# Depthwise convolution on row shifts stacked through a DRAM scratch, with GpSimd making the normalised image

## What was changed

X1 is now evicted by ScalarE with a bias that already subtracts the group mean, worked out ahead from the statistics of x (`x1_shift`, `x1_group_mean`, `channel_means`, `centring_bias`), into an image with zero borders. SyncE writes each padded image to a scratch in DRAM and reads it back three times, shifted by a row each time, into 3 x 32 partitions by 4 groups of channels. All nine taps are then f32 matmuls over 96 rows of these stacks with 32 output channels each, twelve per half image, into the four quarters of a bank's partitions. The high and low parts, the centring pass and VectorE's taps are gone. The statistics of X1 and X2 are sums and sums of squares that VectorE accumulates; VectorE makes every X2 and GpSimd makes every Y. The group mean left out of X1 comes back in `bias2`.

```diff
-        X1 = sb("X1", [128, B, N])
-        xc = sb("xc", [128, 3, PH, PW])
-        xh = sb("xh", [128, 2, PH, PW], F32R)
-        xl = sb("xl", [128, 2, PH, PW], F32R)
-        acc = sb("acc", [128, 2, N])
...
+        X1 = sb("X1", [128, B, PH, PW])
+        shared = sb("shared", [128, STACKS * CGS * WIDE])
+        stack = shared[0:STACK, :].rearrange("p (s g n) -> p s g n", s=STACKS, g=CGS)
...
             sp.dma_start(lat[:, :], late).then_inc(late_loaded, 16)
+            def write_padded(b):
+                sp.wait_ge(x1_ready, 2 * b + 2)
+                if b == 0:
+                    sp.wait_ge(pads_set, 2)
+                sp.dma_start(scratch[b], X1[:, b, :, :].rearrange("p h w -> p (h w)")).then_inc(written[b], 16)
+            def read_shifted(b):
+                sp.wait_ge(written[b], 16)
+                if b >= STACKS:
+                    sp.wait_ge(conv_done, 2 * (b - STACKS) + 2)
+                for k in range(KS):
+                    sp.dma_start(stack[k * CG:(k + 1) * CG, b % STACKS, :, :],
+                                 scratch[b, :, k * PW:k * PW + WIDE].rearrange("(g c) n -> c g n", g=CGS)
+                                 ).then_inc(stacked[b], 16)
+            write_padded(0)
+            for b in range(1, 5):
+                write_padded(b)
+                read_shifted(b - 1)
+            for b in range(5, B):
+                write_padded(b)
+            for b in range(4, B):
+                read_shifted(b)
             for b in STORES:
...
+            def channel_means(g):
                 lo, hi = X_GROUPS[g]
-                dve.wait_ge(bias0_done, g + 1)
-                nc.vector.tensor_copy(bias0[:, lo:hi], ps_bias0[:, lo:hi]).then_inc(bias0_ready, 1)
+                dve.wait_ge(shift_done, g + 1)
+                nc.vector.tensor_tensor(x1_mean[:, lo:hi], ps_shift[:, lo + hi:2 * hi], x_stat[:, lo:hi, 0],
+                                        ALU.add).then_inc(x1_mean_ready, 1)
+                nc.vector.tensor_copy(bias0[:, lo:hi], ps_shift[:, 2 * lo:lo + hi]).then_inc(bias0_ready, 1)
+            def centring_bias(g):
+                lo, hi = X_GROUPS[g]
+                dve.wait_ge(gmean_done, g + 1)
+                dve.wait_ge(bias0_ready, g + 1)
+                nc.vector.tensor_tensor(x1_bias[:, lo:hi], bias0[:, lo:hi], ps_gmean[:, lo:hi],
+                                        ALU.subtract).then_inc(x1_bias_ready, 1)
+                nc.vector.tensor_copy(x1_gmean[:, lo:hi], ps_gmean[:, lo:hi]).then_inc(gmean_ready, 1)
...
+            def x1_squares(b):
+                dve.wait_ge(x1_ready, 2 * b + 2)
+                nc.vector.scalar_tensor_tensor(rows(Y[:, b, :]), inner(b), 1.0, inner(b), ALU.mult, ALU.mult,
+                                               accum_out=x1_sq[:, b:b + 1]).then_inc(x1_sq_ready, 1)
...
+            x1_squares(0)
+            centring_bias(2)
+            l0_weights(4)
+            x1_squares(1)
+            taps = CGS * KS
+            nc.vector.tensor_tensor(dw_stack[:, :, :],
+                                    vec[0:STACK, V_DW:V_DW + taps].unsqueeze(2).to_broadcast([STACK, taps, CG]),
+                                    vec[0:STACK, V_PICK:V_PICK + CG].unsqueeze(1).to_broadcast([STACK, taps, CG]),
+                                    ALU.mult).then_inc(dw_stack_ready, 1)
+            channel_means(3)
+            l0_weights(5)
+            x1_variances(0)
+            x1_squares(2)
+            centring_bias(3)
+            l0_weights(6)
+            x1_squares(3)
+            l0_weights(7)
+            x1_variances(1)
+            for b in range(4, 6):
+                x1_squares(b)
...
-                nc.vector.scalar_tensor_tensor(X2[:, b, :], hid2[:, b % 2, :], mask2[:, b:b + 1], X1[:, b, :], ALU.mult,
-                                               ALU.add).then_inc(x2_late, 1)
...
+                nc.vector.scalar_tensor_tensor(rows(X2[:, b, :]), rows(hid2[:, b % 2, :]), mask2[:, b:b + 1], inner(b),
+                                               ALU.mult, ALU.add, accum_out=x2_sums[:, b, 0:1]).then_inc(x2_ready, 1)
+                dve.wait_ge(x2_ready, b + 1)
+                nc.vector.scalar_tensor_tensor(Y[:, b, :], X2[:, b, :], 1.0, X2[:, b, :], ALU.mult, ALU.mult,
+                                               accum_out=x2_sums[:, b, 1:2]).then_inc(x2_sums_ready, 1)
+            def x2_variances(b):
+                dve.wait_ge(x2_stat_done, b + 1)
+                at = 416 + 2 * b
+                nc.vector.tensor_scalar(x2_nm[:, b:b + 1], ps_small[:, at:at + 1], -1.0, None,
+                                        ALU.mult).then_inc(x2_nm_ready, 1)
+                dve.wait_ge(x2_nm_ready, b + 1)
+                after(step(nc.vector.scalar_tensor_tensor(x2_var[:, b:b + 1], x2_nm[:, b:b + 1], ps_small[:, at:at + 1],
+                                                          ps_small[:, at + 1:at + 2], ALU.mult, ALU.add)))
+                nc.vector.tensor_scalar(x2_ve[:, b:b + 1], x2_var[:, b:b + 1], 0.0, EPS, ALU.max,
+                                        ALU.add).then_inc(x2_ve_ready, 1)
...
+            pw_weights(0)
+            x1_variances(2)
+            x1_squares(6)
+            for b in range(B):
+                if b >= 1:
+                    x2_variances(b - 1)
+                if b + 1 < B:
+                    pw_weights(b + 1)
+                if b == 0:
+                    x1_squares(7)
+                if b == 1:
+                    x1_variances(3)
+                second(b)
+            x2_variances(B - 1)
...
+            def x1_shift(g):
...
+                nc.tensor.matmul(ps_shift[:, 2 * lo:2 * hi], l0_t[:, :], nmr_u[:, 2 * lo:2 * hi], start=True,
+                                 stop=True).then_inc(shift_done, 1)
+            def x1_group_mean(g):
+                lo, hi = X_GROUPS[g]
+                pe.wait_ge(x1_mean_ready, g + 1)
+                if g >= 1:
+                    pe.wait_ge(gmean_ready, g)
+                if g == 3:
+                    pe.wait_ge(x1_ve_ready, 1)
+                nc.tensor.matmul(ps_gmean[:, lo:hi], gavg, x1_mean[:, lo:hi], start=True,
+                                 stop=True).then_inc(gmean_done, 1)
...
+                for h in range(2):
+                    if b >= 1:
+                        pe.wait_ge(x1_ready, 2 * (b - 1) + h + 1)
+                    nc.tensor.matmul(ps_mix[h][:, 0:HALF], l0_b[:, b % 2, :], half(X[:, b, :], h),
+                                     start=True, stop=True).then_inc(l0_done, 1)
...
+            def x2_stats(b):
+                pe.wait_ge(x2_sums_ready, b + 1)
...
+                    pe.wait_ge(x2_ve_ready, b)
+                nc.tensor.matmul(ps_small[:, 416 + 2 * b:418 + 2 * b], gavg_n[:, :], x2_sums[:, b, :], start=True,
+                                 stop=True).then_inc(x2_stat_done, 1)
...
+            def depthwise(b, h):
+                if h == 0:
+                    pe.wait_ge(stacked[b], 16 * KS)
+                if b == 0:
+                    pe.wait_ge(dw_stack_ready, 1)
+                else:
+                    pe.wait_ge(hid_ready, 2 * (b - 1) + h + 1)
+                for kw in range(KS):
+                    for g in range(CGS):
+                        window = stack[:, b % STACKS, g, :].rearrange("p (h w) -> p h w", w=PW)
+                        ins = nc.tensor.matmul(ps_conv[h][g * CG:(g + 1) * CG, 0:HALF], dw_stack[:, g * KS + kw, :],
+                                               window[:, h * HR:(h + 1) * HR, kw:kw + W],
+                                               start=(kw == 0), stop=(kw == KS - 1))
+                ins.then_inc(conv_done, 1)
...
+            x1_shift(0)
...
             routed(0)
+            x1_group_mean(0)
             keep_clock(ps_conv[0], HALF)
...
+            x1_shift(1)
+            x_stats(2)
+            keep_clock(ps_conv[0], HALF)
+            x1_group_mean(1)
+            routed(1)
+            routed(2)
+            x1_shift(2)
+            x_stats(3)
+            routed(3)
+            x1_group_mean(2)
+            routed(4)
+            x1_shift(3)
+            x1_stats(0)
+            x1_group_mean(3)
+            routed(5)
+            routed(6)
+            routed(7)
+            for b in range(B):
+                depthwise(b, 0)
+                if b >= 1:
+                    pointwise(b - 1)
+                if b >= 2:
+                    x2_stats(b - 2)
+                depthwise(b, 1)
+                if b <= 2:
+                    x1_stats(b + 1)
+                if b >= 3:
+                    gram(b - 3)
+                if b >= 2:
+                    turn(b - 2)
             pointwise(7)
-            group_stats(11)
-            gram(2)
-            turn(3)
-            gram(3)
-            turn(4)
-            group_stats(12)
-            gram(4)
-            turn(5)
+            x2_stats(6)
+            gram(5)
             turn(6)
-            gram(5)
+            gram(6)
+            x2_stats(7)
```

(175 more changed lines are left out.)

415 lines of the change are left out of this document (109 added, 306 removed).

## The program it belongs to

```python
x = x + L0(gn(x))            # a routed 1x1 convolution; the sum is X1 in the kernel
# L1, on gn(X1):
h = depthwise_3x3(gn(x), dw_w, pad=1) + dw_b
h = relu(bn1(h))
h = where(max|h| per image and channel < 4.0, 0, h)
h = conv_1x1(h, pw_w) + pw_b
h = relu(bn2(h))
h = where(max|h| per image and channel < 0.001, 0, h)
x = x + h                    # X2 in the kernel
# L2, on Y = gn(X2): covariance of Y over all pixels of all images,
# 10 Newton steps on it, and a whitening matrix applied to Y
x = x + whiten_rotate(gn(x)) # X3
# L3: attention by rows and columns on gn(X3)
x = x + attention(gn(x))
```

## The kernel as it stood

| | us |
|---|---|
| median of 3 runs (163.96 to 165.11) | 164.4 |
| the profiled execution: own time | 166.04 |
| the profiled execution: span of the trace | 164.3 |
| TensorE matmul busy | 132.7 (81%) |
| VectorE busy | 122.1 (74%) |
| GpSimd busy | 114.4 (70%) |
| TensorE weight load busy | 109.2 (66%) |
| ScalarE busy | 77.4 (47%) |
| chain that ended last, share of the span | PE 34%, POOL 26%, DVE 24%, issue 9%, ACT 3%, DMA 2% |

### Profiler output for the unedited kernel

One profiled execution on the slowest core, in us unless ns is written; L12 is line 12 of the kernel. 1 busy time (PEld: TensorE's weight loads), 2 busy tenths in 40 slices (PEclk: granted clock), 3 DMA queues, 4 the chain that ended last, 5 costly groups with the idle time before them and its releaser, 6 DMA issues.

```text
span 164.3 us, 2382 instructions
## 1 busy us (share of the span) xinstructions
PE 132.7 (81%) x710; PEld 109.2 (66%) x710; DVE 122.1 (74%) x336; ACT 77.4 (47%) x173; POOL 114.4 (70%) x211
## 2 busy tenths in 40 slices
PE   0897786898895799979968979859999899987730
PEld 0665586688794699969956659658777677745410
DVE  3997913989696976995699764454665898788993
ACT  4702510264909296395775874332322594543420
POOL 2633878396899999979977838899800736495960
PEclk9999978999999569999996999995999999999985
DMA  3970000000000000000000000000000000000346
GB/s 129 333 291 0 0 2 0 4 0 0 0 2 0 4 0 0 0 0 6 0 0 0 0 0 4 2 0 0 0 0 6 0 2 0 0 0 4 144 173 258
DMA packets 2749, 5.60 MB, mean 34 GB/s; under 512 B 432, under 2 KB 432, under 8 KB 2736
## 3 DMA queue, kind: packets, MB, share of 16 engines
q1 hardware_dynamic: 2736, 5.45, 9.1%
HBM read 3.09 MB, written 2.36 MB: 33 GB/s over the span
## 4 chain that ended last, share of the span: by engine, by line
PE 34%; POOL 26%; DVE 24%; issue 9%; ACT 3%; DMA 2%; SPq 0%; POOLq 0%; DVEq 0%; ACTq 0%
PE bank L824 7%; PE bank L913 6%; PE bank L1020 5%; DVE X L755 5%; POOL xl L1333 4%; POOL xc L1326 4%; POOL grp_r L1310 3%; PE bank L1005 3%; PE bank L996 3%; POOL grp_sq L1304 2%; DVE acc L548 2%; POOL grp_nm L1300 2%; PE bank L871 2%; DMA fst<-first_in 2%; PE bank L999 2%
## 5 line engine op out<-in xcount | busy, mean ns | idle before, releaser
L913 PE MATMUL bank<-xh,diag_hi 128*128 128x288 f32 x80 | 26.9, 336 | 1.1 <-DVE acc L540 1.1
L913 PE MATMUL bank<-xl,diag_hi 128*128 128x288 f32 x80 | 25.7, 321 | 0.0
L913 PE MATMUL bank<-xh,diag_lo 128*128 128x288 f32 x80 | 25.6, 321 | 0.0
L548 DVE SCALAR_TENSOR_TENSOR acc<-xc,vec,acc 128x576 f32<-128x576 f32 x24 | 24.8, 1034 | 0.6
L824 PE MATMUL bank<-X,fst 128*128 128x288 f32 (+4 forms) x76 | 21.8, 396 | 0.0
L913 PEld LDWEIGHTS bank<-xh,diag_hi 128*128 128x128 f32 x80 | 16.7, 208 | 1.8 <-issue 1.4
L913 PEld LDWEIGHTS bank<-xl,diag_hi 128*128 128x128 f32 x80 | 16.7, 208 | 0.2
L913 PEld LDWEIGHTS bank<-xh,diag_lo 128*128 128x128 f32 x80 | 16.6, 207 | 0.0
L824 PEld LDWEIGHTS bank<-X,fst 128*128 128x128 f32 x76 | 15.0, 225 | 2.2
L1127 ACT ACTIVATE X<-bank,bias 128x288 f32<-128x288 f32 x16 | 7.1, 493 | 18.0 <-PE bank L857 18.0
L871 PE MATMUL bank<-hid,pw_b 128*128 128x288 f32 x32 | 11.1, 477 | 3.9 <-DVE pw_b L563 3.9
(11 more groups left out here) (194 smaller groups left out, 336.7 us busy)
## 6 DMA issues: line engine op xcount, KB each, us to landing
X<-x_in SPq DMA_DIRECT2D x8, 288.0 KB, 5.7
out<-X SPq DMA_DIRECT2D x8, 288.0 KB, 2.1
lat<-late_in SPq DMA_DIRECT2D x1, 416.0 KB, 7.0
fst<-first_in SPq DMA_DIRECT2D x1, 256.0 KB, 3.0
vec<-vectors_in SPq DMA_DIRECT2D x1, 37.5 KB, 1.9
```

What stands on the lines that cost most here:

```text
L548: ins = nc.vector.scalar_tensor_tensor(rows(acc[:, b % 2, :]), shifted(xc, b % 3, TAPS[t], 0, H), vec[:, V_DW + t:V_DW + t + 1], rows(acc[ ...
L913: ins = nc.tensor.matmul(ps_conv[h][:, 0:HALF], w[:, t, :], shifted(part, b % 2, TAPS[t], h * HR, HR), start=(t == 0 and k == 0), stop=(t ...
```

## Expected

GpSimd's 8.36 us an image was taken as the old pace, TensorE's 7.4 as the new. Start 25, slots two of 5 and six of 7.4, last image 12: 91.4 instead of 104.3, so 164.4 to about 152 us, range 144 to 182.

## On the chip

Run time went down by 4.0%.

The changed kernel takes 158.0 us (median of 4 runs, 157.56 to 161.34) against 164.5 us before. The ratio is 0.960, with a 95% interval of 0.954 to 0.965, so it is 6.5 us faster by the medians. The prediction was 152 us, with a range of 144 to 182.

The account below looks back on a forecast made before the run.

Parts of the forecast that it names:

- f32 matmuls that write different quarters of a bank's partitions overlap: Depthwise matmuls on TensorE: the four quarters mostly overlap, so an image's 24 cost 4 us rather than 11.8.
- The pace of the slots: Convolution stage: GpSimd's 8.36 us an image gives way to TensorE's 7.4, 4 us depthwise plus 3.4 other work.
- the sum: Time up to the shift: 25, two slots of 5, six of 7.4, and 12 give 91.4 us instead of 104.3.
- the start at 25 us: First depthwise matmul: the first image's DRAM round trip stands ahead of it, so it starts near 25 us, before 21.46.
- the way of the last image: After the last slot, up to the shift: pointwise, masks, X2, squares, factors and Y on GpSimd take 12 us.
- The transfers: DRAM round trip: 0.35 MB out and 0.96 MB back, about 4 us an image at 333 GB/s, under the new pace.
- The rival: Depthwise on TensorE: quarters do not overlap, a slot takes 15 us, kernel about 215 us; chance of slower 0.26.
- partial overlap: Depthwise on TensorE: quarters overlap only partly, limited by weight loads, giving 165 to 190 us; chance of slower 0.26.

## Review

### Why the kernel is faster, and why by 6.5 us and not 12

**The main cause.** The change is faster because an image costs less in the convolution stage on each of the three engines that were busy there. From the first depthwise matmul to the shift, GpSimd's busy time fell from 67.4 to 30.9 us, VectorE's from 61.8 to 27.1 and TensorE's from 71.9 to 57.9, and the stage from 82.9 to 67.9 us. That the passes over whole images had to leave GpSimd and VectorE is shown by putting them back, unused, into the changed kernel. With four of GpSimd's old kinds (centring, low part, masking, sum; 4.4 us an image there) it took 172.5 us in place of 158.0; with five of the kind of VectorE's taps (3.4 us an image) ahead of the masking of each image, 182.9 us. Either load alone more than uses up the gain of 6.5 us, partly by way of a lower clock behind longer waits of TensorE, and the second figure holds for that place in VectorE's program. The old kernel showed GpSimd's part from the other side: with its low part left out it took 159.5 us in place of 164.4.

**TensorE's part, which no run separates.** The depthwise matmuls of an image took 4.5 us at full clock in the old kernel and 3.2 in the new one; over the stage their busy time fell from 39.2 to 29.5 us. Another 5.8 us, five of the eight routed images, only moved ahead of the stage, and are part of why the start is 8.3 us longer. No run gives the changed kernel just the old kernel's TensorE time. An estimate goes by a run in which the same depthwise matmuls stood in another order and took 3.06 us more an image, 24.5 in all: it cost 16 us, so 9.7 us would be worth about 6. Freeing the two other engines was necessary, but how the 6.5 us divide among the three is not shown.

**What makes it possible.** The prediction took it that f32 matmuls that write different quarters of a bank's partitions overlap, so that the 24 of an image cost 4 us rather than 11.8. They cost 3.2 us: twelve in 1.6 us, 0.13 us each, 3.7 times faster than one of 128 by 128 at 0.49. In that other order, with the three matmuls of a quarter one after another and the quarters in turn, twelve took 3.1 us and the kernel 174.1 us, slower than before the change. The Trainium skill, in TensorE: Matmul & The Clock Gate, "Packing small matmuls", states that matmuls with outputs in separate groups of 32 partitions run concurrently, 2.38 times faster for three. This trace agrees that they do, with 3.7 times for four.

**The pace of the slots.** The prediction read GpSimd's 8.4 us as the old pace and forecast 7.4 us on TensorE. A full-clock slot is 6.2 us, and the eight slots with their waits and half-clock stretches took 53.7 us (29.7 to 83.4) against 54.4 forecast. That the sum came out is luck, as its errors offset each other: the depthwise matmuls were sized at 4 us and are 3.2, TensorE's other work in a slot at 3.4 us and is 3.0, and the waits with their clock were left out. That GpSimd alone was the old pace was too simple: with 1.43 us taken from each of its slots in the old kernel they shortened by 0.7 us, and TensorE was busy 29.9 of the 34.3 us of the four old slots compared.

**The step that failed: the start at 25 us.** The prediction let the first depthwise wait for the round trip through DRAM only, 3.5 us behind the old start of 21.5. It starts at 29.7. What stands ahead of it is TensorE's own program, in which all eight routed images come before the first depthwise, where three did before. The last round of statistics for them ends at 24.5, and the last three routed images take 5.2 us, 1.1 of them because the clock was at half for the first 3.4. With the transfers removed altogether it still started at 28.4, and with the transfers in place and those three images at full clock, in the run with the other order of the depthwise matmuls, at 27.9. So the transfers are not what holds it. The start is 4.7 us of the shortfall.

**The mis-sized term: the way of the last image.** From the last depthwise to the product that follows the shift it is 14.3 us (83.4 to 97.7), where the sum had 12. TensorE stands still in it for 2.1 and 2.5 us before the two last images are turned, because GpSimd makes Y behind the factors. With the start 4.7 us late, the slots 0.7 short and this way 2.3 long, the product comes at 97.7 and not at 91.4, and in the profiled execution the Newton stage adds 2.0 us.

**What was not in the sum: the clock.** The granted clock of the convolution stage was 0.87 in the profiled execution (0.92 before) and that of the Newton stage 0.76 (0.93). Matmuls ran at the lower of the two levels (1.2 in place of 2.4 GHz) from 24.5 to about 28, from 46.7 to 51.8, from 72.3 to about 80 and from about 93 to about 110 us, in each case after TensorE had waited: 0.9, 0.6 and 0.5 us for ScalarE, GpSimd and VectorE, 1.2 and 0.6 us for VectorE and GpSimd, 1.3 us for VectorE, and 2.1 us for GpSimd. Such a wait does not always end so: in the kernel without transfers TensorE waited 1.3 us for the same sums, and the 24 matmuls behind it still took 1.66 us and not 2.97. With filler matmuls in all but the first of these pauses and the same work otherwise, the kernel took 153.0 us, 5 us less, at a clock of 0.951. That is nearly the 152 forecast, by other terms: a start of 29.4, eight slots of 5.9 us (47.5) and 14.0 us for the last image, 90.8 against the 91.4 of the sum.

**The transfers.** The prediction sized them at 4 us an image and put them under the pace. The DMA engines are full from 24 to 55 us, at 207 to 282 GB/s and not the 333 of the loads, and still no slot waits: from the first depthwise to the sums of X2 in slot 6 it is 42.25 us with them and 42.17 without. The time without them was about 154 us, but its profile gains only in stretches that ran at a higher clock; whether the transfers have any part in the clock stays open.

**The other side.** The rival was that the quarters do not overlap, for 215 us, with 165 to 190 for partial overlap. The overlap came, so neither applied. With the other order, which doubles the time of the depthwise matmuls, the kernel took 174.1 us, inside the range for partial overlap; no run had matmuls without any overlap, so the price of 215 us is untested.

### What to carry to other kernels

Moving work to a faster form on TensorE pays here because the two engines whose passes sit between one matmul and the next are freed, and because the new form takes TensorE less time as well. The busy time of the whole span hides the second part (132.7 us before, 128.0 after); the stage shows it (71.9 and 57.9). Test the first part by putting the passes back as dummies, and mind where in the engine's program they stand. When an engine's loop is freed, look next at what its waits do to TensorE's clock: fillers in waits of 0.5 to 2.5 us were worth 5 us here, beside the 6.5 of the change. And the start of a new stage is read from the order of the engine's program, not only from the transfer in front of it.

### What the runs showed of the hardware that was not expected

Four f32 matmuls of 96 rows and 32 columns by 288, written to four quarters of one bank, take 0.53 us together (1.59 / 3), hardly more than one of 128 by 128 (0.49). With the three taps of a quarter as neighbours in place of the four quarters, the same matmuls still run at 0.26 us each and not 0.49; why twice and not once was not tested. Weight loads of 96x32 took 109 ns, those of 128x128 190 ns. VectorE's busy share of 40% in a stage (27 of 68 us) was no measure of the room in it: 27 us of passes ahead of the masking cost 25 us.
